# Attention layers of a small language model: score tiles reduced two at a time, with four PSUM banks for them and two for the transposed tiles

### Which function is being tuned?

```python
qs = (xc @ wq.T).reshape(B, S, H, 2, F)          # H = 8, F = 8: 16 groups of 8 rows
ks_ = (xc @ wk.T).reshape(B, S, H, 2, F)
scores = jnp.einsum('bqhif,bkhif->ibhqk', qs, ks_) * F ** (-0.5)
atts = jax.nn.softmax(scores, axis=-1)
att = atts[0] - dw * atts[1]
vs = (xc @ wv.T).reshape(B, S, H, D // H)
o = jnp.einsum('bhqk,bkhe->bqhe', att, vs)
o = o / jnp.sqrt(jnp.mean(o * o, axis=(-2, -1), keepdims=True) + RMS_EPS) * rw
xa = (o.reshape(B, S, D) @ wo.T + bob) * (1.0 - dw)
xc = xa + xc
h = _layernorm(xc, g1, bn1)
h = jax.nn.gelu(h @ w1.T + bb1, approximate=False)
xc = h @ w2.T + bb2 + xc
```

### What does the change do?

The PSUM banks of the layers are divided anew: `st_ps` has two banks instead of three, `s_ps` is two double banks (four banks) instead of three. Two score tiles of one slot pair go into one double bank, and one VectorE operation reduces both; it writes two columns of `mx`, four apart. The waits follow: a transposed tile waits for the exponential of the tile two before it (was three), a score tile for the reduction of the pair two before its own. Nothing else is changed.

```diff
-        st_ps = [ps(f"st_ps{i}", [P, TOK]) for i in range(3)]
-        s_ps = [ps(f"s_ps{i}", [P, TOK]) for i in range(3)]
+        st_ps = [ps(f"st_ps{i}", [P, TOK]) for i in range(2)]
+        s_ps = [ps(f"s_ps{i}", [P, 2, TOK]) for i in range(2)]
...
-                pe.wait_ge(exp_done, count(t - 2))
+                pe.wait_ge(exp_done, count(t - 1))
                 rows = slice(HALF * (g % 2), HALF * (g % 2) + MROWS)
-                mm(st_ps[t % 3][:], k_ops[par][rows, g // 2, kt * P:(kt + 1) * P], q_ops[par][rows, g // 2, :],
+                mm(st_ps[t % 2][:], k_ops[par][rows, g // 2, kt * P:(kt + 1) * P], q_ops[par][rows, g // 2, :],
...
-                pe.wait_ge(s_taken, count(t - 2))
+                pe.wait_ge(s_taken, count(t // 2 - 1))
                 rows = slice(HALF * (g % 2), HALF * (g % 2) + CROWS)
-                mm(s_ps[t % 3][:], q_ops[par][rows, g // 2, qt * P:(qt + 1) * P], k_ops[par][rows, g // 2, :],
+                mm(s_ps[t // 2 % 2][:, g % 2, :], q_ops[par][rows, g // 2, qt * P:(qt + 1) * P], k_ops[par][rows, g // 2, :],
...
-                A(probs[:, s % 4, n % 4, :], st_ps[t % 3][:], ACT.Exp, scale=SCALE).then_inc(exp_done, 1)
+                A(probs[:, s % 4, n % 4, :], st_ps[t % 2][:], ACT.Exp, scale=SCALE).then_inc(exp_done, 1)
...
             def maximum(im, n):
+
+                if n % 2 == 0:
+                    return
                 g, qt = score_tile(n)
                 f, t = n // 32, im * TILES + n
                 dve.wait_ge(s_ready, t + 1)
-                if n % 32 == 0:
+                if n % 32 == 1:
                     dve.wait_ge(mxt_done, count(2 * (im - 1) + f + 1))
-                c = 16 * (n // 16 % 2) + 4 * (g % 4) + qt
-                V.reduce_max(mx[:, f, c:c + 1], s_ps[t % 3][:], AX.X).then_inc(s_taken, 1)
+                c = 8 * (n // 8 % 4) + qt
+                V.reduce_max(mx[:, f, c:c + 5:4], s_ps[t // 2 % 2][:], AX.X).then_inc(s_taken, 1)
...
-                dve.wait_ge(s_taken, im * TILES + 32 * (f + 1))
+                dve.wait_ge(s_taken, im * TILES // 2 + 16 * (f + 1))
```

### Where does the old version spend its time?

The page is one execution under the profiler, slowest core; times in us unless marked ns, Lnnn a source line. Parts: engine busy times, 40 slices in busy tenths (PEclk is TensorE's granted clock), DMA queues, the critical chain, the costliest instruction groups (busy, mean ns, idle before and its releaser), DMA issues. The chain is left out here.

```text
span 4670.5 us, 79185 instructions
## 1 busy us (share of the span) xinstructions
PE 4004.9 (86%) x24162; PEld 1444.2 (31%) x24162; DVE 3626.6 (78%) x8224; ACT 3197.2 (68%) x5743; POOL 1827.9 (39%) x2585
## 2 busy tenths in 40 slices
PE   3545455599999999999999999999999999999954
PEld 2222222123333333333333333333333333333323
DVE  3666666588888888888888888888888888888729
ACT  1223222168888888888888888888888888888843
POOL 4333332223334444433434444334344444334338
PEclk7667666589999999999999999999999999999975
DMA  3112211222323222233222232323232223332112
GB/s 108 51 57 59 62 51 48 64 81 90 96 86 97 86 91 88 93 93 94 90 89 94 86 93 89 96 90 95 86 97 86 93 86 94 92 95 89 57 53 68
DMA packets 388026, 386.64 MB, mean 83 GB/s; under 512 B 104280, under 2 KB 341256, under 8 KB 385904
## 3 DMA queue, kind: packets, MB, share of 16 engines
q1 hardware_dynamic: 381472, 369.15, 25.4%
q0 software_dynamic: 6144, 12.60, 1.0%
HBM read 234.92 MB, written 146.53 MB: 82 GB/s over the span
## 5 line engine op out<-in xcount | busy, mean ns | idle before, releaser
L576 DVE TENSOR_REDUCE mx<-s_ps 128x1 f32<-128x512 f32 x4096 | 2614.3, 683 | 584.1 <-PE s_ps L313 573.8
L477 ACT ACTIVATE probs<-st_ps 128x512 f32<-128x512 f32 x4096 | 2243.0, 605 | 612.1 <-PE st_ps L301 601.2
L313 PE MATMUL s_ps<-k_ops,q_ops 48*128 48x512 bf16 x4096 | 1296.2, 387 | 18.2 <-DMA k_ops<-scr_k 3.0
L301 PE MATMUL st_ps<-q_ops,k_ops 51*128 51x512 bf16 x4096 | 1204.1, 383 | 21.8 <-ACT probs L477 20.6
L325 PE MATMUL o_ps<-probs,v_ops 128*32 128x512 f32 x8192 | 1093.5, 606 | 0.0
L301 PEld LDWEIGHTS st_ps<-q_ops,k_ops 51*128 51x128 bf16 x4096 | 273.0, 94 | 1153.5 <-ACT probs L477 993.8
L716 POOL CAST m_parts<-mxT 128x32 bf16<-128x32 f32 x128 | 26.8, 210 | 1034.4 <-DVE mxT L582 1034.4
L313 PEld LDWEIGHTS s_ps<-k_ops,q_ops 48*128 48x128 bf16 x4096 | 311.2, 93 | 373.5 <-DVE mx L576 308.0
L1147 ACT ACTIVATE t_probs<-t_st_ps 125x512 f32<-125x512 f32 x256 | 145.0, 595 | 282.2 <-PE t_st_ps L1067 281.0
L746 POOL TENSOR_SCALAR o_neg<-o_norm,ndw 128x512 f32<-128x512 f32 x64 | 99.7, 1558 | 576.7 <-DVE o_norm L593 576.7
L385 PE MATMUL work_ps<-hT,wt 128*128 128x512 f32 x512 | 290.0, 649 | 30.4 <-ACT hT L509 27.7
(11 more groups left out here) (194 smaller groups left out, 4446.9 us busy)
## 6 DMA issues: line engine op xcount, KB each, us to landing
scr_q<-parts SPq DMA_DIRECT2D x384, 128.0 KB, 1.9
scr_k<-parts SPq DMA_DIRECT2D x384, 128.0 KB, 1.9
q_ops<-scr_q SPq DMA_DIRECT2D x512, 96.0 KB, 2.2
k_ops<-scr_k SPq DMA_DIRECT2D x512, 96.0 KB, 2.3
wt<-in_w_tail SPq DMA_DIRECT2D x64, 708.0 KB, 4.5
xs<-x_hist SPq DMA_DIRECT2D x64, 256.0 KB, 2.8
xt<-x_hist SPq DMA_DIRECT2D x64, 256.0 KB, 2.7
x_hist<-x SPq DMA_DIRECT2D x64, 256.0 KB, 2.0
```

Of the source, the lines that this page charges most:

```text
L301: mm(st_ps[t % 3][:], k_ops[par][rows, g // 2, kt * P:(kt + 1) * P], q_ops[par][rows, g // 2, :], start=True, stop=True).then_inc(st_ready, 1)
L313: mm(s_ps[t % 3][:], q_ops[par][rows, g // 2, qt * P:(qt + 1) * P], k_ops[par][rows, g // 2, :], start=True, stop=True).then_inc(s_ready, 1)
L477: A(probs[:, s % 4, n % 4, :], st_ps[t % 3][:], ACT.Exp, scale=SCALE).then_inc(exp_done, 1)
L576: V.reduce_max(mx[:, f, c:c + 1], s_ps[t % 3][:], AX.X).then_inc(s_taken, 1)
```

### What were the times without the change?

| | us |
|---|---|
| time before, median of 3 runs | 4674.28 (4659.43 to 4677.55) |
| profiled execution: its own time / its span | 4672.32 / 4670.5 |
| PE busy in the span | 4004.9 (86%) |
| DVE busy | 3626.6 (78%) |
| ACT busy | 3197.2 (68%) |
| row maxima, DVE L576, 4096 operations | 2614.3 busy, 683 ns each |
| exponentials, ACT L477, 4096 operations | 2243.0 busy, 605 ns each |
| transposed tiles, PE L301, idle before | 21.8, of it 20.6 behind ACT |
| score tiles, PE L313, idle before | 18.2 |
| ACT L477, idle before | 612.1, of it 601.2 behind PE |
| DVE L576, idle before | 584.1, of it 573.8 behind PE |

### Did it help?

Slower: a run takes 9.0% more time than it did.

| | before | after |
|---|---|---|
| time, median, us | 4671.85 (4659.43 to 4677.55) | 5090.83 (5082.10 to 5094.36) |
| profiled execution: its time / span, us | 4672.32 / 4670.5 | 5094.36 / 5092.6 |
| PE, DVE, ACT busy | 86%, 78%, 68% | 81%, 69%, 64% |

The ratio is 1.0898, with a 95% interval of 1.0871 to 1.0925: the kernel became slower by 419 us, 6.5 us for each of the 64 items.

A forecast was written before the change was run, and what follows sets the result against it. The prediction took TensorE, with its in-order queue, to set the pace in the layers. It summed 4674 + 480 (lost transposed bank) - 45 (gain at the item's end) = 5109, and predicted 5110 us, between 4940 and 5240.

The forecast's parts named there:

- The main cause: Layers: with two transposed banks, a tile after each weighing waits for an exponential; 7.5 us per item, 480 us.
- TensorE set the pace: Layers: TensorE busy 979.5 of 1000 us, so the cheaper double reduction saves next to nothing by itself.
- The gain at the item's end: End of each item, eight reductions back to back: four banks and a cheaper pair may return 0.7 us, 45 us.
- The strongest way to the other side: In-order queue absorbs exponential waits in other work; item-end gain of 1.1 us per item remains: 4605 us; chance faster 0.04.

### Why was the prediction right, and where its terms were off?

The forecast was 5110 us, between 4940 and 5240; 5090.83 was measured. The main cause is the third bank that the transposed tiles lost: TensorE, which sets the pace, now waits in its queue for exponentials of ScalarE.

**The main cause was named and holds.** The claim was: with two banks the third transposed tile after each weighing waits for an exponential, TensorE's queue is in order, and everything behind it shifts. With the third bank taken away alone the kernel took 5025.16 us against 4669.27, which is 356 of the 419 us. The trace of the changed kernel has such a wait: the third tile starts at the end of the first one's exponential, 0.85 us after the second tile, and the step from weighing to weighing goes from 3.16 to 3.81 us. (The prediction put these two tiles about 0.2 us apart before; they started together, at 2501.49.) With exponentials of 224 ns instead of 601 the changed kernel fell to 4803.72 us, and the kernel before only to 4634.01. The 170 us between these two are for the greater part waits for VectorE, which the same change brought.

**That TensorE set the pace was right.** It was busy for 979.5 of 1000 us, so a wait of 0.6 us in its queue was a delay of the item, and VectorE's 145 us of saved work were worth nothing.

**The size of this term was too high.** I took 7.5 us per item, from 16 steps of 0.6 us less what other work hides (a step goes from one weighing to the next). With the bank alone taken away the items came 60.63 us apart instead of 55.12, 5.51 us more. The wait was placed in every step, behind the weighing, and was to be hidden where a piece of other work stands ahead of the waiting tile. With the bank alone taken away only eight of the 16 steps have a wait of 0.47 us or more, each at the third transposed tile in a row. In seven of the eight the three tiles stand behind a piece of other work, which hides nothing there; what hides the wait is a piece between the second and the third tile. All waits over 0.15 us behind exponentials come to 4.1 us in an item, 0.3 before. Most of the rest is time in which TensorE counts as busy: its busy time rose from 4004.9 to 4103.2 us, 1.5 us per item. Why was not traced.

**The gain at the item's end had the wrong sign.** I credited 0.7 us per item, 45 us in all, to four banks and the cheaper reduction, since eight reductions ran back to back there while TensorE, as I wrote, waited for banks. The profile before had only 18.2 us of idle time in front of score tiles, 0.3 us per item. With two transposed banks the fourth score bank alone gave 60.63 - 60.22 = 0.41 us at full clock. The double reduction cost 61.13 - 60.22 = 0.91: it frees two banks only together (0.47 us of waiting per item) and holds up an addition behind it (0.50 us). Together 0.50 us lost, not 0.7 won.

**The clock was left out.** Some 34 us of the loss (419 - 64 x 6.01) come nearly all from stretches in which TensorE is granted less clock: 0.70 over 20 us in one of them, in an item 5.2 us longer. Before there were none between 1500 and 4000 us. The granted clock is 0.50 from 2549 to 2561 us in the changed kernel, and 1.00 from 2534 to 2547: the lower and the upper of TensorE's two levels, 1.2 and 2.4 GHz. Eight matmuls of the MLP took 1.16 us at the upper and 2.08 where the clock fell at their start. The Trainium skill, "TensorE: Matmul & The Clock Gate", Part 1, lists these two settings of the gate and says that activity opens it. The two settings agree with these traces; that activity opens it agrees with the kernel before, where the first 700 us had TensorE busy for 342 us at a mean of 0.67, and the layers have it busy for 979.5 of 1000 us at 1.00.

So the sum came near by luck, because the errors offset each other: 7.5 - 0.7 = 6.8 us per item was forecast, and 5.5 + 0.5 + 0.5 (34 / 64 for the clock) = 6.5 us were found.

**The strongest way to the other side** was that TensorE's other work absorbs these waits, with 4605 us. It absorbs part of them: 16 steps at 0.6 us would be 9.6 us, and 5.5 were lost. Its gain at the item's end, 1.1 us where my own sum had 0.7 for the same thing, did not come either.

What remains open: what exactly decides in which items the clock falls was not tried, and the double reduction was not timed with three transposed banks, since two double banks and three single ones with the two other tiles make nine. The Trainium skill, "PSUM — Partial Sum Buffer", Specifications (TRN2), gives eight banks per partition; both kernels here use eight (3 + 3 + 1 + 1 and 2 + 4 + 1 + 1), which agrees.

### What carries over to other kernels?

Banks between a saturated engine and the next one are slack for its queue. Before a bank is moved, look in the timeline for the places where the producer comes back from other work and issues several tiles close together, and count them. If there are more than the banks left, the last one waits until the consumer has finished with the first. Here TensorE issued three transposed tiles in a row in eight of the 16 steps of an item. The first one's exponential began 0.42 us after its tile and took 0.60, so with two banks the third tile started 1.08 us after the first, where it had been 0.22. In most of the other steps a piece of other work stood between the second and the third tile, and no tile waited. So the order of the queue helps to set what a bank is worth. Moving the piece between the second and the third tile in the eight steps too was not tried.

Making an operation cheaper on an engine that waits 584 us for TensorE bought nothing here, and merging two of its operations made the first result, and what was queued behind it, later.

### What did the runs show of the hardware?

One VectorE reduction over two banks (128 x 1024, f32) takes 1220 ns, and one over a single bank (128 x 512) 683 ns, so by the lengths of the operations a pair saves 146 ns. Neighbouring operations overlap, and VectorE's busy time for the maxima fell by 145 us only, 71 ns per pair. Back to back, four double ones took 4.61 us (1.15 each), against 5.05 us for eight single ones in the kernel before (1.26 for two):

```profile
1929.40 4.61 DVE L579 TENSOR_REDUCE mx<-s_ps 128x2 f32<-128x1024 f32 x4
```

TensorE's granted clock fell to the lower level again and again in the middle of dense work. With four single score banks TensorE was busy for 913 of 1000 us. It waited 0.20 and 0.58 us behind the end of every item, and in every second item the lower level followed, at 2.5 us per time. With three single banks its longest wait there was 0.12 us, and the clock never fell in the items. That kernel is slower at full clock by 0.41 us per item, and yet the whole was 60 us faster (5025.16 against 5085.66 us). That the spells are the cause was not isolated: they stand before every fall, but also in the items without one.

The kernel before with exponentials over 64 columns, busy for 984 of 1000 us from 2200 to 3200 us, had one such fall between 1500 and 4000 us: the granted clock was 0.50 from 2699 to 2701.5 us, and the item took 56.35 us instead of 54.63. TensorE had just waited 0.93 us for a load:

```profile
2696.48 0.39 PE L301 MATMUL st_ps<-q_ops,k_ops 51*128 51x512 bf16 x1 [0.93 <-DMA q_ops<-scr_m]
```

That was the longest of its 13 waits of over 0.15 us for this load; the others, of at most 0.58 us, had no fall behind them, and neither had a wait of 0.73 us for VectorE at 1275.8 us. Why the load came late was not traced.
